# Head of an attention and mixture-of-experts kernel: new order on TensorE, new places in PSUM, another form of the bias

## The edit

The attention, the output bias and the output product of group f come before the transform and projection of group f + 1 on TensorE; the products back to tokens come behind them, and the products for the router's logits last. PSUM is laid out anew: the scores and the turned attention move to the bank of the turned output, the router's part of y beside z, and y of the last group goes to the banks of q, k and v. The bias of the projection, a float32 product of one row, becomes a bf16 product of three rows, which GpSimd prepares. Within the ranking of the top two the steps of the softmax stand earlier, its last multiplication among them, and the table of Exp is loaded at the end of the round before. The filler matmuls move, and so do some splits of the weights into high and low parts.

```diff
-SPLITS, DVE_LOW = 8, 3
+SPLITS, DVE_LOW = 8, 2
...
-WAIT_START, WAIT_ROWS, WAIT_COUNTS, WAIT_OF, WAIT_X1 = 66, 14, 12, 6, 20
+WAIT_START, WAIT_RED, WAIT_EXP, WAIT_ROWS = 90, 16, 16, 30
...
-BIAS, N_BIAS = parts([("bqkv", 3 * D), ("bout", SEQS * D)])
+BIAS, N_BIAS = parts([("bqkv", 3 * D), ("bout", SEQS * D), ("pick", 3)])
...
-        dft_, small, z_, of_t, route_ = pb[0][:, 0:SEQS * P], pb[1], pb[1][:, P:P + SEQS * ZW], pb[4], pb[5]
-        yr = pb[4][:, SEQS * P:SEQS * P + TG * E]
+        dft_, small, z_, of_t, route_ = pb[0][:, 0:SEQS * P], pb[4][:, SEQS * P:512], pb[1][:, 0:SEQS * ZW], pb[4], pb[5]
+        yr = pb[1][:, SEQS * ZW:SEQS * ZW + TG * E]
         x_lg = pb[0][:, SEQS * P:SEQS * P + NT * E]
-        qkv, y = pair[1], pair[3]
+        qkv = pair[1]
+        y_of = [pair[3]] * (NG - 1) + [pair[1]]
...
-            sp.dma_start(bias[:], bias_in).then_inc(s_bias, 16)
...
+            nc.gpsimd.memset(dc[:], 0.0).then_inc(s_dc, 1)
+            pool.wait_ge(s_dc, 1)
+            nc.gpsimd.memset(dc[:, 0:1], 1.0).then_inc(s_dc, 1)
+
+            def scaled_bias():
+
+                pick = bias[:, BIAS["pick"]]
+                pool.wait_ge(s_bias, 16)
+                nc.gpsimd.tensor_scalar(bqkv[:], bias[:, BIAS["bqkv"]], float(S), None, ALU.mult).then_inc(s_bq, 1)
+                pool.wait_ge(s_bq, 1)
+                nc.gpsimd.tensor_copy(b_high[:], bqkv[:]).then_inc(s_bq, 1)
+                pool.wait_ge(s_bq, 2)
+                nc.gpsimd.tensor_tensor(b_rest[:], bqkv[:], b_high[:], ALU.subtract).then_inc(s_bq, 1)
+                pool.wait_ge(s_bq, 3)
+                nc.gpsimd.tensor_copy(b_mid[:], b_rest[:]).then_inc(s_bq, 1)
+                pool.wait_ge(s_bq, 4)
+                nc.gpsimd.tensor_tensor(b_rest[:], b_rest[:], b_mid[:], ALU.subtract).then_inc(s_bq, 1)
+                nc.gpsimd.tensor_scalar(b_parts[:], b_high[:], pick[:, 0:1], None, ALU.mult).then_inc(s_bq, 1)
+                nc.gpsimd.tensor_scalar(b_mid[:], b_mid[:], pick[:, 1:2], None, ALU.mult).then_inc(s_bq, 1)
+                pool.wait_ge(s_bq, 7)
+                nc.gpsimd.tensor_tensor(b_parts[:], b_parts[:], b_mid[:], ALU.add).then_inc(s_bq, 1)
+                nc.gpsimd.tensor_scalar(b_low[:], b_rest[:], pick[:, 2:3], None, ALU.mult).then_inc(s_bq, 1)
+                pool.wait_ge(s_bq, 9)
+                nc.gpsimd.tensor_tensor(b_parts[:], b_parts[:], b_low[:], ALU.add).then_inc(s_bq, 1)
+
+            scaled_bias()
...
             for c in range(SPLITS):
                 high_of_w13(c)
-            for c in range(DVE_LOW, DVE_LOW + 2):
+            for c in range(DVE_LOW, DVE_LOW + 3):
                 low_of_w13(c)
             norm1(2, 0, TG)
+            pool.wait_ge(s_x1, 1)
+            for c in range(DVE_LOW + 3, SPLITS):
+                low_of_w13(c)
             norm1(3, 0, TG)
-            pool.wait_ge(s_x1, 1)
-            for c in range(DVE_LOW + 2, SPLITS):
-                low_of_w13(c)
...
+            act.dma_start(bias[:], bias_in).then_inc(s_bias, 16)
...
-            act.wait_ge(s_bias, 16)
-            nc.scalar.activation(bqkv[:], bias[:, BIAS["bqkv"]], ACT.Copy, scale=float(S)).then_inc(s_bq, 1)
             deviations1(group(0), 1)
...
             load_table(ACT.Exp)
             exponents(0)
+            spectrum(1)
             router_products_out()
-            spectrum(1)
             of_out(0)
             z_out(0)
             load_table(ACT.Sqrt)
-            deviations1(group(2), 3)
             squares2(0, 0)
             squares2(0, 1)
             deviations2(0)
+            deviations1(slice(2 * TG, NT), 3)
             x_logits_out(0)
-            deviations1(group(3), 4)
+            load_table(ACT.Exp)
             x_logits_out(1)
             for g in range(NG - 1):
                 f = g + 1
-                load_table(ACT.Exp)
                 exponents(f)
                 if f == NG - 1:
                     act.wait_ge(s_gap, EARLY_TILES // TG)
                     nc.scalar.activation(e2[:, 0:EARLY_TILES], gap[:, 0:EARLY_TILES], ACT.Exp, scale=-1.0).then_inc(s_e2, 1)
                 load_table(ACT.Sqrt)
+                of_out(f)
+                z_out(f)
                 if f + 1 < NG:
                     spectrum(f + 1)
-                of_out(f)
-                z_out(f)
-                deviations3(g)
-                norm3(g, 0, 2)
-                squares2(f, 0)
-                norm3(g, 2, TS)
-                squares2(f, 1)
-                deviations2(f)
-                if f + 1 < NG:
+                    deviations3(g)
+                    norm3(g, 0, 2)
+                    squares2(f, 0)
+                    norm3(g, 2, TS)
+                    squares2(f, 1)
+                    deviations2(f)
+                    load_table(ACT.Exp)
                     x_logits_out(f + 1)
-                norm3(g, TS, TG)
+                    norm3(g, TS, TG)
+                else:
+                    squares2(f, 0)
+                    squares2(f, 1)
+                    deviations2(f)
+                    deviations3(g)
+                    norm3(g, 0, TG)
...
                         largest(f)
-                    if f is not None and n % TOP == 3:
+                    if f is not None and n % TOP == 2:
                         negated(f)
+                    if b == 0 and n % TOP == 4:
+                        scales1(2, NG, 3)
+                    if f is not None and n % TOP == 6:
+                        total(f)
                     if f is not None and n % TOP == 7:
-                        total(f)
-                    if f is not None and n % TOP == 9:
                         inverted(f)
+                    if f is not None and n % TOP == 8:
+                        weighted(f)
...
             negated(0)
-            low_of_w13(0)
             total(0)
             inverted(0)
             weighted(0)
-            low_of_w13(1)
+            low_of_w13(0)
             spread(0)
             stats1(2)
-            moments1(2)
             stats1(3)
-            scales1(2)
-            moments1(3)
-            low_of_w13(2)
             filtered(1)
+            low_of_w13(1)
+            moments1(2, NG, 3)
             for g in range(NG - 1):
...
                 top2(g)
-                weighted(f)
-                residuals(g, f)
+                spread(f)
+                residuals(g)
                 ended = [r for r in range(NB - 1) if f == BATCHES[r][1]]
...
             scales2(NG - 1)
+            logits_of(NG - 1)
             residuals(NG - 1)
-            logits_of(NG - 1)
             low(0, 0)
             low(1, 1)
             inverted3(NG - 1)
...
-                    T.matmul(qkv[:, q, 0:3 * D], ident[0:1, :], bqkv[:], start=True, stop=False)
+                    T.matmul(qkv[:, q, 0:3 * D], dc[:], b_parts[:], start=True, stop=False)
...
+            def z_bias(f):
+
+                at_least(pe, s_lgm, f)
+                T.matmul(z_, ident[0:1, :], boutx[:].rearrange("p q z -> p (q z)"), start=True, stop=False)
+
             def spectra_out(f):
 
-                T.matmul(z_, ident[0:1, :], boutx[:].rearrange("p q z -> p (q z)"), start=True, stop=False)
                 pe.wait_ge(s_oft, f + 1)
...
             def tokens_out(m, q):
-                at_least(pe, s_x1, TG * (m - 1) + TS * (q + 1))
+                pe.wait_ge(s_zs, m + 1)
+                if y_of[m] is pair[3]:
+                    at_least(pe, s_x1, TG * (m - 1) + TS * (q + 1))
                 for t in range(TS):
-                    ins = T.matmul(y[:, q, t * P:(t + 1) * P], ginv[:, t * P:(t + 1) * P], zs[:, q, 0:D],
+                    ins = T.matmul(y_of[m][:, q, t * P:(t + 1) * P], ginv[:, t * P:(t + 1) * P], zs[:, q, 0:D],
                                    start=True, stop=True)
                 ins.then_inc(s_y, 1)
...
+            pe.wait_ge(s_bq, 10)
+            pe.wait_ge(s_dc, 2)
+            biases(0)
             pe.wait_ge(s_front, 16)
-            pe.wait_ge(s_bq, 1)
-            biases(0)
-            keep_busy(WAIT_ROWS, pb[5])
             transform(0, 0)
             transform(0, 1)
...
             scores(0)
             router_products()
             transform(1, 1)
+            biases(1)
             attention(0)
-            biases(1)
-            turned_of(0)
             pe.wait_ge(s_woutc, 2)
             pe.wait_ge(s_wr, 1 + SEQS)
+            z_bias(0)
+            turned_of(0)
+            projection(1, 0)
             spectra_out(0)
-            projection(1, 0)
             projection(1, 1)
-            y_logits(0)
             tokens_out(0, 0)
             tokens_out(0, 1)
+            y_logits(0)
             x_logits(0)
             x_logits(1)
             pe.wait_ge(s_const, 4)
             for g in range(NG - 1):
                 f = g + 1
+                keep_busy(WAIT_RED, pb[4])
                 scores(f)
+                pe.wait_ge(s_xlc, min(g + 2, NG))
+                keep_busy(WAIT_EXP, pb[0])
+                attention(f)
```

(72 more changed lines are left out.)

## The program it belongs to

```python
x = L0_attn_query                                   # (8, 512, 128)
x = x + _layernorm(attn(_layernorm(x)))
x = x + _layernorm(ffn(_layernorm(x)))

# attn: H = 16 heads of HD = 8, the lowest M = 64 frequencies of S = 512
qkv = query @ w_qkv.T + b_qkv
q_fft, k_fft, v_fft = filt(to_freq(q), freq_q), filt(to_freq(k), freq_k), filt(to_freq(v), freq_v)
scores = jnp.sum(jnp.real(q_fft * jnp.conj(k_fft)), axis=-1, keepdims=True)
attn = jax.nn.softmax(scores, axis=2)               # over the frequencies
out = jnp.real(jnp.einsum('bhfd,fs->bhsd', attn * v_fft, fft_base))
return out.transpose(0, 2, 1, 3).reshape(b, s, d) @ w_out.T + b_out

# ffn: E = 8 experts, F = 256, K = 2
logits = x @ router_w
top_vals, top_idx = jax.lax.top_k(logits, K)
importance = jax.nn.softmax(top_vals, axis=-1)
gate = jax.nn.silu(jnp.einsum('th,ehf->etf', x, w1))
up = jnp.einsum('th,ehf->etf', x, w3)
expert_out = jnp.einsum('etf,efh->eth', gate * up, w2)
out = jnp.einsum('te,eth->th', combine, expert_out)
```

## Where the time went without the edit

| | before |
|---|---|
| median of 3 runs | 281.29 us |
| profiled execution, its own time | 282.64 us |
| span of the profile | 280.8 us |
| TensorE matmul busy | 215.0 us (77%) |
| VectorE / ScalarE / GpSimd busy | 168.9 / 169.6 / 157.7 us |
| mean granted clock of TensorE | 0.847 |
| first product with expert weights starts | 99.58 us |
| last expert product (L1516) ends | 238.07 us |

### Profiler output for the unedited kernel

The page is one execution under the profiler, slowest core; times in us unless marked ns, Lnnn a source line. Parts: engine busy times, 40 slices in busy tenths (PEclk is TensorE's granted clock), DMA queues, the critical chain, the costliest instruction groups (busy, mean ns, idle before and its releaser), DMA issues.

```text
span 280.8 us, 5486 instructions
## 1 busy us (share of the span) xinstructions
PE 215.0 (77%) x1398; PEld 180.4 (64%) x1399; DVE 168.9 (60%) x659; ACT 169.6 (60%) x570; POOL 157.7 (56%) x176
## 2 busy tenths in 40 slices
PE   8969999799569278899999999999999999000000
PEld 8645878658449156688888888888988897000000
DVE  3788579857680579544444445776766643430784
ACT  2543541922922675677777777777777777930772
POOL 7175427577777000777777774047777777772000
PEclk9995989658855769999999999999999999755555
DMA  7999970111411010444554449343333321113942
GB/s 225 425 303 411 423 302 0 32 47 56 126 55 53 14 36 2 125 125 135 155 155 140 127 131 119 88 117 93 89 88 93 91 89 47 56 47 113 303 135 75
DMA packets 42817, 36.82 MB, mean 131 GB/s; under 512 B 8385, under 2 KB 39105, under 8 KB 42290
## 3 DMA queue, kind: packets, MB, share of 16 engines
q1 hardware_dynamic: 38482, 27.76, 32.4%
q0 software_dynamic: 4320, 8.89, 10.0%
HBM read 18.80 MB, written 17.83 MB: 130 GB/s over the span
## 4 chain that ended last, share of the span: by engine, by line
PE 63%; DVE 12%; ACT 8%; DMA 7%; POOL 4%; issue 3%; SPq 1%; POOLq 0%; ACTq 0%
PE pair L1516 15%; PE pair L1445 7%; PE pair L1446 7%; PE pair L1447 7%; PE pair L1508 7%; DMA w<-in_w 5%; POOL yo L600 4%; PE pair L1424 3%; PE pair L1365 3%; PE pair L1378 2%; PE pair L1321 2%; ACT squares L625 2%; PE pair L1374 2%; ACT xn L641 2%; PE pair L1414 2%
## 5 line engine op out<-in xcount | busy, mean ns | idle before, releaser
L559 POOL DMA_INDIRECT xg<-xn,slots x64 | 62.4, 975 | 42.6 <-DVE slots L1116 19.8
L1516 PEld LDWEIGHTS pair<-w,hidt 128*128 128x128 f32 x348 | 50.1, 190 | 13.5 <-issue 7.8
L1516 PE MATMUL pair<-w,hidt 128*128 x348 | 55.1, 281 | 0.4
L1445 PE MATMUL pair<-w13h,xh 128*128 x87 | 42.3, 487 | 8.5 <-DVE xl L1005 8.5
L1010 DVE TENSOR_TENSOR hid<-pair,gate 128x256 f32<-128x256 f32 x87 | 36.8, 423 | 19.2 <-ACT gate L680 18.4
L680 ACT ACTIVATE gate<-pair 128x256 f32<-128x256 f32 x87 | 33.4, 383 | 21.6 <-PE pair L1447 21.4
L1005 DVE TENSOR_TENSOR xl<-pair,xh 128x128 fp32r<-128x128 f32 x87 | 25.3, 292 | 33.8 <-ACT xh L676 33.6
L600 POOL DMA_INDIRECT yo<-fill,out_rows x39 | 37.8, 968 | 11.9 <-issue 9.5
L1446 PE MATMUL pair<-w13l,xh 128*128 x87 | 35.0, 402 | 0.0
L1447 PE MATMUL pair<-w13h,xl 128*128 x87 | 34.7, 399 | 0.0
L749 ACT ACTIVATE hidt<-pair 128x256 f32<-128x256 f32 x87 | 33.2, 382 | 2.0 <-PE pair L1508 1.6
(11 more groups left out here) (168 smaller groups left out, 394.7 us busy)
## 6 DMA issues: line engine op xcount, KB each, us to landing
xe<-xg SPq DMA_DIRECT2D x22, 256.0 KB
xg<-zero SPq DMA_DIRECT2D x6, 512.0 KB, 9.4
yg<-ye SPq DMA_DIRECT2D x12, 256.0 KB, 2.8
xg<-fill SPq DMA_DIRECT2D x1, 2600.0 KB, 15.2
x<-in_query SPq DMA_DIRECT2D x4, 512.0 KB, 10.5
w<-in_w SPq DMA_DIRECT2D x1, 2048.0 KB, 13.3
out_x<-x SPq DMA_DIRECT2D x7, 256.0 KB, 4.6
ya<-in_query_t SPq DMA_DIRECT2D x1, 1024.0 KB, 13.1
```

The costliest lines, as they stand in the source:

```text
L559: pool.indirect_dma_start(out=xg[r], out_offset=bass.IndirectOffsetOnAxis(ap=slots[:, i, k:k + 1], axis=0), in_=xn2[:, k, 0:W if r == NB - ...
L1445: T.matmul(out_, xh[:, c, :], hi, start=True, stop=False)
L1516: ins = T.matmul(pb[6 + k % 2][:, 0:D], hidt[:, k % 2, c * P:(c + 1) * P], w2[:, bass.ds(col + c * D, D)], start=(c == 0), stop=(c == FC - 1))
```

## Measured

New time over old: 0.9524, so faster.

The changed kernel takes 268.47 us, the median of 4 runs (266.93 to 269.42), against 281.51 us for the kernel before beside it (281.29 to 282.57). The ratio is 0.9524, with a 95% interval of 0.9472 to 0.9577: 13.0 us faster. Some executions of a kernel came out over 1.5% above its fastest, at a lower granted clock, and the medians and ranges from here on leave these slow runs out.

The account below looks back on a forecast made before the run. The head, a relay of short steps between TensorE, VectorE and ScalarE, was taken as the bound: 3 + 1.5 + 4 + 4.2 + 2 = 14.7 us gained, less about 3.5, leaves 11.2 us, so 270.1 us, range 264 to 276.

Parts of the forecast that it names:

- Opening: Opening group: weight split out of the softmax, z's bias ahead of its wait, short bf16 bias product; 3 us earlier.
- Round 0: Earlier middle round: 3.58 us stall of a tiny VectorE operation, which moved GpSimd splits may keep; only 1.5 us counted.
- Round 1: Later middle round: attention first removes VectorE's 4.23 us wait, VectorE's own work then sets the round; about 4 us less.
- Last round: Router's products and filler leave the way of products back to tokens, 4.2 us; earlier softmax and table, about 2 us.
- the softmax and its table: Softmax steps earlier in the ranking and the table loaded ahead: about 2 us more.
- the residuals stay in the way: End of the head: VectorE's residuals still come behind, so the first expert product's 6.90 us wait mostly stays.
- Deduction for the clock: Head: TensorE idles through each softmax, so the 0.50 clock may spread to full-clock transforms; about 3.5 us taken off the gain.

## Review

### Why the prediction came out, and which of its steps did not

The forecast was 270.1 us (264 to 276), and the kernel took 268.47 us. The sum is close, but its terms are not all right.

**Main cause.** The kernel is faster because the head hands over to the expert products 12.86 us earlier (first expert product at 86.72 us, before at 99.58 us); the expert products and the tail kept their length within 1.4 us. The head is cut here where VectorE completes the router's logits of a group: an opening up to the first group, rounds 0 and 1, and a last round up to the first expert product. Of the 12.86 us 2.2 lie in the opening, none in round 0, 3.3 in round 1 and 7.4, more than half, in the last round. There the relay lost links: the turned output starts 2.3 us sooner after the logits (4.84 us for 7.17), since the multiplication by the attention stands ahead of the residuals and the softmax steps stand earlier; and the products to tokens start 5.3 us sooner behind it (2.13 us for 7.39), since the router's products and 20 fillers (1.89 and 2.29 us) and the output bias no longer stand between. With the router's products and 20 fillers put back ahead of the products to tokens the kernel took 272.19 us, against 269.44 us for an unchanged copy, and the last round was 3.7 us longer. With the softmax steps put back it took 271.21 us, with a last round 1.5 us longer. These times are from another chip than the copy's, on which the kernel before was 1.9 us slower, so it is the rounds that carry the reading.

**What the new order on TensorE is worth is not shown.** With the old order and the old place of the multiplication on VectorE put back together the kernel took 274.45 us (copy 269.44 us), and the first expert product came 7.3 us later. But 3.7 us of that lie in the last round, which has no next transform, so they belong to the place on VectorE; round 1 took 16.63 us, as in the copy (16.47 us); and the 4.6 us in round 0 are gone (19.84 us, copy 20.04 us) once the 32 fillers around the scores are taken out as well. The parts at the first expert product (7.3 us for order and place, 3.2 for the softmax, 4.5 for the end of the last round, -2.2 for the bias) add up to 12.8 us, as much as before and the copy differ (99.58 - 86.76), but that is chance: stretch by stretch they give -6.0, 6.9, 1.9 and 10.1 us, where before and the copy differ by 0.4, 1.1, 4.2 and 7.1 us.

**Opening: forecast 3 us, measured 2.2 us, and one half of it was missed.** Two profiles of the changed kernel differ by 1.8 us here (the copy's gives 0.4 us), so the size is uncertain. Of the new bias the prediction counted only the shorter product. It did not count its preparation: ten operations on GpSimd, most of them waiting for the one before, of 0.5 to 1.3 us each although the rows are only 384 wide on three partitions. The last starts at 11.49 us, and the first transform at 12.86 us instead of 9.95 us. With three operations instead of ten the transform started at 9.56 us and the first expert product came 2.8 us earlier, so this loss is real; the rest of the opening won it back (17.3 us from first transform to logits in the first profile and 19.1 us in the copy's, 22.4 us before). With the float32 product put back, and the ten operations gone, the kernel took 267.35 us, and the first expert product came 2.2 us earlier; the ranges of the times overlap.

**Round 0: forecast 1.5 us, measured none.** The stall of a small VectorE operation did shrink, from 3.58 us to 1.16 us, with the GpSimd splits of weights (two inputs from SBUF) running beside it in both traces and ending with it in both. The Trainium skill (GPSIMD Engine Reference, section 1, Specifications) says that GpSimd's SBUF interfaces are shared with VectorE, with contention when the VectorE instruction has two SBUF inputs, as this one has; these two rows agree. But VectorE now stood idle for 4.46 us until the scores came (1.37 us before), behind the router's logits (3.05 us, 1.92 us before and in the copy) and 16 new fillers (1.87 us, half clock). And the next transform and projection did not leave the way: they stand ahead of the products to tokens, which start 7.4 us behind the multiplication by the attention, before 4.7 us. The step missed these because it looked at what the old order made wait, and not at what the new one makes wait.

**Round 1: forecast 4 us, measured 3.3 us, for the wrong reason.** The prediction took the 4.23 us wait for the attention as the gain. The wait did go, and the multiplication by the attention comes 7.0 us sooner after the logits (4.1 us for 11.0); but the products to tokens start 8.4 us behind it where they started 4.8 us behind it before, since transform and projection now stand there. VectorE's own work does not set the round either: it is busy for 13.35 of 17.38 us. With the old order and the old place put back, the round still took 16.63 us, and its wait was 1.25 us. What shortened the round is what TensorE's line takes. Before, transform, float32 bias product and projection took 3.78, 2.92 and 2.93 us at half clock. In the old order without the fillers around the scores transform and projection ran at half clock too (3.75 and 2.93 us), with a bf16 bias product of 0.82 us, and the round took 18.93 us; with the fillers they took 2.71 and 1.56 us, and the round 16.63 us. So in that order the granted clock is worth 2.3 us, and the shorter bias product saves up to 2.1 us at half clock (0.82 us for 2.92 us). At the copy's clock the float32 product made the round 1.0 us longer (17.47 us, copy 16.47 us), which is within the scatter between profiles, as are the 0.8 us of the softmax. The wait of 4.23 us was real, but it was long because of the half clock and the float32 bias product.

**Last round: forecast 6.2 us, measured 7.4 us.** The mechanism was right. The router's products and fillers take 1.89 and 2.29 us and lie on the only line; putting them back made the round 3.7 us longer. The rest was undersized: 2 us were forecast for the softmax and its table alone. Putting these back cost 1.5 us (19.75 us, for 18.28 us), and the multiplication by the attention no longer stands behind five residual tiles (2.5 us at the turned output). From the start of the products to tokens to the first expert product 11.0 us pass, before 10.9 us, so the forecast that the residuals stay in the way held. The load of a table takes 1.28 us in the trace, and the next activation starts 1.29 us after the load does. The Trainium skill (ScalarE: Activation LUTs, What ACT_TABLE_LOAD costs) has about 1.28 us for the load, which agrees, and adds a drain of about 1.38 us, which does not appear between these two rows; the measurement decides.

**Deduction for the clock: 3.5 us, in the main unneeded, and its premise was wrong.** The prediction feared that TensorE, idling through the softmax, would lose the clock for transforms that ran at full clock. But in the rounds of the kernel before they ran near half clock already: 16 products took 3.57 and 3.78 us, against 2.00 us for the first transform. The mean granted clock fell in round 0 (0.76 for 0.87) and hardly in round 1 (0.70 for 0.72), in the copy's profile it was 0.83 and 0.88, and it rose in the last round (0.78 for 0.59). Errors of both signs, the missed preparation and round 0 against the last round and this deduction, make the total as close as it is.

**Open.** How much of round 1 is due to the fillers under the new order was not run, nor was round 0 in the new order without them; the 2.3 us are from the old order. Why the clock falls in one round behind the same fillers that hold it up in the next is not known. Some parts of the change (the place of the multiplication on VectorE, the logits of the last group ahead of its residuals, the moved splits, the merged norms of groups 2 and 3) were never put back alone. With old order, old place and float32 bias product together only one run, of 273.32 us, can be compared.

### What to carry to other kernels

In a relay between engines, put first on each queue what another engine waits for, and what nobody waits for (here the router's products and the residuals) behind it; then read the same queue again for what now stands ahead of the next short step, since work that is only moved, as the next group's transform here, can come back in the next wait. A cheaper operation must be priced with its preparation: here a bf16 product that saves about 1 us a round at full clock needed ten small GpSimd operations, which held up the first transform by 3 us. What filler matmuls do is read from the granted clock of the products behind them, round by round: the same fillers went with a higher clock in one round and a lower one in another.

### What the runs showed that I had not expected

- Small operations on GpSimd are long: on 3 partitions by 384 elements a float32 scaling took 1.18 us, a cast to bf16 0.49 us, a difference 0.90 us, and a scaling to bf16 with the factor from a column 1.24 to 1.32 us.
- With the same 32 fillers in the old order one round was 2.3 us shorter (16.63 us with, 18.93 us without; granted clock 0.79 and 0.57) and the one before 4.8 us longer (24.64 us with, 19.84 us without; granted clock 0.65 and 0.80), so that the kernel's time moved by only 0.6 us.
- Two profiles of the same kernel differed by 1.8 us in the opening and by 1.1 and 0.9 us the other way in the next two rounds, and still reached the first expert product at 86.72 and 86.76 us.
